# Three-kind attention on a changing ring of score banks

## What was changed

Three things change. Scores no longer have a bank for each head: they go round a ring of banks that is four banks at first, five from unit 8 and six from unit 32 (banks 6 and 7 join, bank 5 leaves), with changes behind that as result banks fall free; a score waits for the unit that last used its bank. The six items follow one another in blocks 2 to 7. Results are taken by halves of 512 columns, each as soon as its last values are in: the first global half after block 8, the second after block 16, then the local halves, the first dilated half after block 20. The reciprocal of a dilated half stays with ScalarE, as a logarithm and an exponential.

```diff
-def results_tensor(pe, k, n, first, proj=None):
-
-    nc, s = k.nc, k.s
-    for c in range(NCH):
+def results_tensor(pe, k, n, first, proj=None, halves=range(NCH)):
+
+    nc, s = k.nc, k.s
+    for c in halves:
         pe.wait_ge(s.g_y, n * NCH + c + 1)
         nc.tensor.matmul(bank(k, first + c), k.m.sumrow, k.g.y[:, CH * c:CH * c + CH], start=True, stop=True).then_inc(s.g_bc, 1)
...
+def half_scalar(act, k, n, first, pv, c):
+
+    nc, s = k.nc, k.s
+    act.wait_ge(s.g_pv, pv)
+    act.wait_ge(s.g_acc, n * NCH + c - 1)
+    nc.scalar.copy(k.g.y[:, CH * c:CH * c + CH], bank(k, first + c)).then_inc(s.g_y, 1)
+
+
+def half_inverse(act, k, n, first, inv, c):
+
+    nc, s = k.nc, k.s
+    half = k.g.rec[:, CH * c:CH * c + CH]
+    act.wait_ge(s.g_bc, n * NCH + c + 1)
+    nc.scalar.activation(half, bank(k, first + c), ACT.Ln).then_inc(s.g_norm, 1)
+    act.wait_ge(s.g_norm, inv + 1)
+    nc.scalar.activation(half, half, ACT.Exp, scale=-1.0).then_inc(s.g_norm, 1)
+
+
+def half_vector(dve, k, n, first, own, c, add):
+
+    nc, s = k.nc, k.s
+    half = slice(CH * c, CH * c + CH)
+    dve.wait_ge(s.g_bc, n * NCH + c + 1)
+    nc.vector.reciprocal(k.g.rec[:, half], bank(k, first + c)).then_inc(s.g_own, 1)
+    dve.wait_ge(s.g_own, own + 1)
+    out = k.g.t if add else k.g.acc
+    i = nc.vector.tensor_tensor(out[:, half], k.g.y[:, half], k.g.rec[:, half], ALU.mult)
+    if add:
         i.then_inc(s.g_own, 1)
-        dve.wait_ge(s.g_own, add)
-        i = nc.vector.tensor_tensor(k.g.acc[:, :], k.g.acc[:, :], k.g.t[:, :], ALU.add)
+        dve.wait_ge(s.g_own, own + 2)
+        i = nc.vector.tensor_tensor(k.g.acc[:, half], k.g.acc[:, half], k.g.t[:, half], ALU.add)
     i.then_inc(s.g_acc, 1)
...
-ITEMS = {2: "shift1", 4: "shift2", 6: "q", 8: "k", 10: "v", 12: "vd"}
+ITEMS = {2: "shift1", 3: "shift2", 4: "q", 5: "k", 6: "v", 7: "vd"}
+HALVES = [(0, 0, 8), (0, 1, 16), (1, 0, 17), (1, 1, 18), (2, 0, 20), (2, 1, 22)]
+
+
+def score_banks():
+
+    joins, leaves = {8: [5], 32: [6, 7], 76: [5], 84: [6]}, {32: [5], 64: [6], 68: [7], 80: [5]}
+    ring, last, out = [0, 1, 2, 3], {}, []
+    for u in range(MIX):
+        ring = [b for b in ring if b not in leaves.get(u, [])]
+        if u in joins:
+            last = {b: n for b, n in last.items() if b not in joins[u]}
+            ring = joins[u] + ring
+        b = ring.pop(0)
+        out.append((b, last.get(b)))
+        last[b] = u
+        ring.append(b)
+    return out
+
+
+SCORE_BANKS = score_banks()
...
-    rows, x, qa, to = headrows(unit.j), unit.x, k.g.qas[unit.kind], BANK * unit.j
+    rows, x, qa, to = headrows(unit.j), unit.x, k.g.qas[unit.kind], BANK * SCORE_BANKS[u][0]
...
-                if u >= GH:
-                    pe.wait_ge(s.g_exp, t.exp + u - 3)
+                free = SCORE_BANKS[u][1]
+                if free is not None:
+                    pe.wait_ge(s.g_exp, t.exp + free + 1)
+                elif u == 32:
+                    pe.wait_ge(s.grp_aug, t.max + 3)
+                    if new is not None:
+                        pe.wait_ge(s.g_vds, new.it + 1)
+                elif u == 76:
+                    pe.wait_ge(s.g_acc, t.norm * NCH + 2)
+                elif u == 84:
+                    pe.wait_ge(s.g_acc, t.norm * NCH + 3)
                 score(k, t, u)
             if block == 0:
                 maxima_tensor(k, t.kk, MAXIMA - 1, GH)
             if block == 1:
                 pe.wait_ge(s.g_max, t.it * REDUCED + REDUCED)
-            for kind in range(2):
-                if block == ENDS[kind] + 1:
-                    results_tensor(pe, k, t.norm + kind, RESULT_BANK[kind])
-            if block == ENDS[0] + 1:
-                pe.wait_ge(s.grp_aug, t.max + 3)
-                if new is not None:
-                    pe.wait_ge(s.g_vds, new.it + 1)
+            for kind, c, end in HALVES:
+                if block == end + 1:
+                    results_tensor(pe, k, t.norm + kind, RESULT_BANK[kind], halves=[c])
             if block == ENDS[1] + 1:
-                pe.wait_ge(s.g_acc, t.norm + 1)
+                pe.wait_ge(s.g_acc, t.norm * NCH + 1)
             for u in range(max(GH * block - GH, 0), GH * block):
+                if u == 80:
+                    pe.wait_ge(s.g_acc, t.norm * NCH + 2)
                 pe.wait_ge(s.g_exp, t.exp + u + 1)
                 value(k, t, u)
...
-    results_tensor(pe, k, t.norm + 2, RESULT_BANK[2])
-    pe.wait_ge(s.g_acc, t.norm + 2)
+    results_tensor(pe, k, t.norm + 2, RESULT_BANK[2], halves=[1])
+    pe.wait_ge(s.g_acc, t.norm * NCH + 4)
...
-            nc.scalar.activation(k.g.pr[u % 8][:, :], bank(k, u % GH), ACT.Exp).then_inc(s.g_exp, 1)
-            for kind in range(2):
-                if u == GH * ENDS[kind] + GH - 1:
-                    results_scalar(act, k, t.norm + kind, RESULT_BANK[kind], t.pv + GH * ENDS[kind])
-        results_scalar(act, k, t.norm + 2, RESULT_BANK[2], t.pv + MIX)
-        inverse_scalar(act, k, t.norm + 2, RESULT_BANK[2], t.inv + 2)
+            nc.scalar.activation(k.g.pr[u % 8][:, :], bank(k, SCORE_BANKS[u][0]), ACT.Exp).then_inc(s.g_exp, 1)
+            for kind, c, end in HALVES:
+                if u == GH * end + GH - 1:
+                    half_scalar(act, k, t.norm + kind, RESULT_BANK[kind], t.pv + GH * end, c)
+        half_inverse(act, k, t.norm + 2, RESULT_BANK[2], t.inv, 0)
+        half_scalar(act, k, t.norm + 2, RESULT_BANK[2], t.pv + MIX, 1)
+        half_inverse(act, k, t.norm + 2, RESULT_BANK[2], t.inv + 2, 1)
...
-        results_vector(dve, k, t.norm, RESULT_BANK[0], t.inv + 1)
-        results_vector(dve, k, t.norm + 1, RESULT_BANK[1], t.inv + 2, add=t.it + 1)
+        for kind, c, end in HALVES[:4]:
+            half_vector(dve, k, t.norm + kind, RESULT_BANK[kind], t.it * 6 + (c, 2 + 2 * c)[kind], c, kind == 1)
...
-        dve.wait_ge(s.g_norm, t.inv + 2 + (NCH + c + 1))
-        i = nc.vector.tensor_tensor(k.g.t[:, :].rearrange("p (m r) -> p r m", r=DIL)[:, 2 * c:2 * c + 2, :],
-                                    k.g.y[:, half].rearrange("p (r m) -> p r m", r=2),
-                                    k.g.rec[:, half].rearrange("p (r m) -> p r m", r=2), ALU.mult)
-    i.then_inc(s.g_acc, 1)
+        dve.wait_ge(s.g_norm, t.inv + 2 * (c + 1))
+        dve.wait_ge(s.g_acc, t.norm * NCH + 4)
+        nc.vector.tensor_tensor(k.g.t[:, :].rearrange("p (m r) -> p r m", r=DIL)[:, 2 * c:2 * c + 2, :],
+                                k.g.y[:, half].rearrange("p (r m) -> p r m", r=2),
+                                k.g.rec[:, half].rearrange("p (r m) -> p r m", r=2), ALU.mult).then_inc(s.g_acc, 1)
```

More of the change, by code:

```diff
@@ L1516, in results_tensor @@
     if proj is not None:
-        pe.wait_ge(s.g_acc, n + 1)
+        pe.wait_ge(s.g_acc, n * NCH + NCH)
         for c in range(NCH):
@@ L1524, in results_scalar @@
     act.wait_ge(s.g_pv, pv)
-    act.wait_ge(s.g_acc, n)
+    act.wait_ge(s.g_acc, n * NCH)
     for c in range(NCH):
@@ L1547, in last_vector @@
         dve.wait_ge(s.g_norm, p + (NCH + c + 1))
-        i = nc.vector.tensor_tensor(k.g.acc[:, half], k.g.y[:, half], k.g.rec[:, half], ALU.mult)
-    i.then_inc(s.g_acc, 1)
-def results_vector(dve, k, n, first, norm, add=None):
+        nc.vector.tensor_tensor(k.g.acc[:, half], k.g.y[:, half], k.g.rec[:, half], ALU.mult).then_inc(s.g_acc, 1)
+def half_scalar(act, k, n, first, pv, c):
     nc, s = k.nc, k.s
[L1555 to L1560, removed]
+    act.wait_ge(s.g_pv, pv)
[17 more added lines that the diff above has]
+    if add:
         i.then_inc(s.g_own, 1)
-        dve.wait_ge(s.g_own, add)
-        i = nc.vector.tensor_tensor(k.g.acc[:, :], k.g.acc[:, :], k.g.t[:, :], ALU.add)
+        dve.wait_ge(s.g_own, own + 2)
+        i = nc.vector.tensor_tensor(k.g.acc[:, half], k.g.acc[:, half], k.g.t[:, half], ALU.add)
     i.then_inc(s.g_acc, 1)
@@ L1718, in turn @@
     at = b * BCOL + PAD
-    return bundle(it=it, gi=a.gi + it, norm=a.first_norm + it * 3, inv=a.first_inv + it * (2 + 2 * NCH), max=a.first_max + it * 3,
+    return bundle(it=it, gi=a.gi + it, norm=a.first_norm + it * 3, inv=a.first_inv + it * 2 * NCH, max=a.first_max + it * 3,
                   exp=it * MIX, pv=a.first_pv + it * MIX, proj=a.first_proj + it, x=k.xn[:, at:at + T], resid=k.resid[:, at:at + T],
@@ L1886, in finish_tensor @@
     nc, s = k.nc, k.s
-    pe.wait_ge(s.g_acc, t.norm + 3)
+    pe.wait_ge(s.g_acc, t.norm * NCH + 6)
     for c in range(NCH):
@@ L2475, in plan @@
             n.norm += kinds * B * GROUPS
-            n.inv += (kinds - 1 + 2 * NCH) * B * GROUPS
+            n.inv += 2 * NCH * B * GROUPS
             n.pv += pv * B * GROUPS
```

## The program it belongs to

```python
# one layer of eight; x is (2, 1024, 128); H = 16 heads of DH = 8, WIN = 128, DIL = 4
x = x + _L1_attn_b_ref(_layernorm(x, axis=-1), L1_attn_b_w_qkv, L1_attn_b_w_out)

q, k, v = jnp.split(x @ w_qkv, 3, axis=-1)            # each to (b, s, H, DH)
s_loc = jnp.einsum('bnihd,bnjhd->bnhij', qw, kw) * scale     # windows of 128 tokens
p_loc = jax.nn.softmax(s_loc, axis=-1)
o_loc = jnp.einsum('bnhij,bnjhd->bnihd', p_loc, vw).reshape(b, s, H, DH)
s_dil = jnp.einsum('bighd,bjghd->bghij', qd, kd) * scale     # every fourth token
p_dil = jax.nn.softmax(s_dil, axis=-1)
o_dil = jnp.einsum('bghij,bjghd->bighd', p_dil, vd).reshape(b, s, H, DH)
s_glb = jnp.einsum('bihd,bjhd->bhij', q, k) * scale          # all tokens
p_glb = jax.nn.softmax(s_glb, axis=-1)
o_glb = jnp.einsum('bhij,bjhd->bihd', p_glb, v)
o = (o_loc + o_dil + o_glb) * (1.0 / 3.0)
return o.reshape(b, s, d) @ w_out
```

## Where the time went without the edit

| what | value |
|---|---|
| median time of 3 runs (range) | 7711.0 us (7710.5 to 7711.45) |
| the profiled execution: time / span | 7722.8 us / 7721.0 us |
| PE (TensorE) busy, share of the span | 6506.7 us, 84% |
| DVE (VectorE) busy | 4999.6 us, 65% |
| ACT (ScalarE) busy | 3263.0 us, 42% |
| exponentials of layer G (L1951), 704 | 366.7 us busy, 664.3 us idle before them |
| reciprocals of its results (L1556), 16 | 104.9 us busy, 6557 ns each |

### Profiler output for the unedited kernel

How to read it: one execution, slowest core, us unless ns; L and a number is a source line. 1 busy time by engine, 2 the same in 40 slices (tenths; PEclk the granted TensorE clock), 3 DMA queues, 4 the chain that set the end, 5 groups by cost and what they waited for, 6 DMA issues and landing times.

```text
span 7721.0 us, 222704 instructions
## 1 busy us (share of the span) xinstructions
PE 6506.7 (84%) x99776; PEld 4026.9 (52%) x99776; DVE 4999.6 (65%) x6160; ACT 3263.0 (42%) x4768; POOL 2485.7 (32%) x1722
## 2 busy tenths in 40 slices
PE   7879999999997657999999999677777679888886
PEld 2236666666663214666666666455555434444344
DVE  7878889999994447888888888222222144655631
ACT  7855556666563004556565555100101114334231
POOL 0035566666662225656656655000000000000000
PEclk8889999999998769999999999665656679889896
DMA  0011111111110001111111111000000100000001
GB/s 16 1 34 34 46 48 45 48 41 50 49 39 33 0 0 50 44 41 47 42 49 48 37 48 39 7 0 0 0 0 12 37 12 1 1 1 1 1 12 49
DMA packets 85134, 204.99 MB, mean 27 GB/s; under 512 B 17424, under 2 KB 42256, under 8 KB 81936
## 3 DMA queue, kind: packets, MB, share of 16 engines
q1 hardware_dynamic: 84240, 191.50, 8.4%
HBM read 64.56 MB, written 1.05 MB: 8 GB/s over the span
## 4 chain that ended last, share of the span: by engine, by line
PE 69%; DVE 16%; ACT 7%; issue 6%; POOL 1%; DMA 1%; DVEq 0%; POOLq 0%; SPq 0%; ACTq 0%
PE ps L690 13%; PE ps L738 9%; PE ps L787 4%; PE ps L1439 4%; PE ps L707 4%; PE ps L753 3%; PE ps L797 3%; PE ps L1767 2%; PE ps L776 2%; DVE g_kn L1930 2%; PE ps L721 2%; PE ps L1785 2%; DVE g_mcs L1930 2%; PE ps L2283 1%; PE ps L2313 1%
## 5 line engine op out<-in xcount | busy, mean ns | idle before, releaser
L646 POOL TENSOR_TENSOR b_sp<-b_raw,b_tab 128x512 f32<-128x512 f32 x768 | 1175.6, 1553 | 148.3 <-ACT b_raw L828 143.2
L690 PE MATMUL ps<-b_wqkv,b_xs 128*128 128x512 f32 x2304 | 1136.7, 616 | 20.2 <-DMA b_xs<-b_y 9.9
L738 PE MATMUL ps<-b_vp,b_pt 32*32 32x64 f32 x24576 | 730.6, 216 | 35.2 <-issue 26.3
L738 PE MATMUL ps<-b_v,b_pt 32*32 32x64 f32 x24576 | 723.7, 214 | 38.0 <-issue 38.0
L652 POOL TENSOR_TENSOR b_a<-b_a,b_inv 128x1024 f32<-128x1024 f32 x192 | 490.3, 2554 | 790.6 <-DVE b_a L1007 790.6
L738 PEld LDWEIGHTS ps<-b_vp,b_pt 32*32 32x32 f32 x24576 | 554.0, 105 | 332.8 <-issue 328.9
L940 DVE TENSOR_TENSOR b_a<-b_raw,b_tab 128x1024 f32<-128x1024 f32 x384 | 606.7, 1580 | 86.8 <-ACT b_raw L828 84.5
L1951 ACT ACTIVATE g_pr<-ps 128x512 f32<-128x512 f32 x704 | 366.7, 604 | 664.3 <-PE ps L1767 607.7
L690 PEld LDWEIGHTS ps<-b_wqkv,b_xs 128*128 128x128 f32 x2304 | 409.5, 191 | 436.7 <-issue 394.4
L828 ACT COPY b_raw<-ps 128x1024 f32<-128x1024 f32 x384 | 388.6, 1012 | 574.0 <-PE ps L690 572.5
L656 POOL TENSOR_TENSOR b_p<-b_p,b_st 128x512 f32<-128x512 f32 x384 | 448.9, 1169 | 504.6 <-DVE b_st L1034 504.2
(11 more groups left out here) (335 smaller groups left out, 12266.8 us busy)
## 6 DMA issues: line engine op xcount, KB each, us to landing
b_vp<-b_v SPq DMA_DIRECT2D x192, 384.0 KB, 3.5
b_vp<-b_v SPq DMA_DIRECT2D x192, 128.0 KB, 3.4
m_w<-in_wexp SPq DMA_DIRECT2D x32, 578.0 KB, 4.5
b_wqkv<-in_watt SPq DMA_DIRECT2D x12, 1536.0 KB, 7.8
b_xs<-b_y SPq DMA_DIRECT2D x384, 32.0 KB, 2.8
f_x<-b_y SPq DMA_DIRECT2D x96, 128.0 KB
b_wf<-in_wffn SPq DMA_DIRECT2D x12, 537.5 KB
b_wo<-in_watt SPq DMA_DIRECT2D x12, 512.0 KB, 4.9
```

What stands on the lines that cost most here:

```text
L646: m = nc.gpsimd.tensor_tensor(out[:, :, c, :], raw[:, :, 1 - c, :], sin, ALU.mult)
L690: m = nc.tensor.matmul(bank(k, at[name] + n), xs[:, :], k.b.wqkv[:, INNER * part + 512 * n:INNER * part + 512 * n + 512], start=True, stop ...
L738: m = nc.tensor.matmul(k.ps[rows, BANK * t.pv + 64 * head:BANK * t.pv + 64 * head + 64], pt[rows, head % 2, head // 2 % 4, c, :], v[rows, ...
```

## Expected

VectorE paces the unchanged maxima, TensorE the rest of a turn. Global blocks 4.5 us plus end 2.6 us give 7.1 us over seven turns, the last about 3: 53 us, less 5 for waits: 48 us, 7663 us (7646 to 7688).

## Measured

The kernel now needs 0.61% less time.

The changed kernel takes 7664.21 us (median of 4 runs, 7654.71 to 7672.17), the kernel before beside it 7710.75 us: a ratio of 0.9939, 95% interval 0.9922 to 0.9956, or 46.5 us less. The forecast was 7663 us.

A forecast was written before the change was run, and what follows sets the result against it.

The forecast's parts named there:

- each item starves ScalarE and so costs 1.2 us beside its own time: Global blocks: an item of 1.98 us idles ScalarE, and the block behind takes 2.26 us for scores instead of 1.07.
- the blocks behind the items run near 2.1 us on six banks: Global blocks behind the pressed items: with five or six banks they should run near 2.1 us.
- The sum for the global blocks, 4.5 us: Blocks 2 to 15 give back about 5.5 us, the first half's row sums take 1 us: 4.5 us a turn.
- halves shorten the end of a turn by 2.6 us: First local scores to next turn's second maximum: 31.4 us instead of 34.0, as TensorE is nearly full there.
- 25.2 us, as forecast: End of a turn: TensorE's 26.7 us from the first local scores, less 1.5 us estimated as waits.
- 6.2 was forecast: End of a turn: 6.2 us for the first maximum (1.14 us on TensorE) and the last multiplies behind it.
- a short wait for the last copy is all that is lost: Behind the six pressed items: exponentials are done when the next scores come; only a short wait, given no size, is lost.
- 7.1: Gain in us per turn: 4.5 us from the global blocks and 2.6 us from the end of the turn.
- the last turn, which has no projections, gives about 3 us: Last turn of the layer, without projections: a gain of about 3 us, against 7.1 us in the others.
- the sum by turns: Whole stage: seven turns of 7.1 us and the last of about 3 us give 53 us.
- The 5 us taken off for unseen waits: Whole kernel: some 5 us deducted from 53 us for waits that can't be seen, leaving 48 us.
- The feared way to slower: Three bank takeovers from half results: TensorE waits 4.5 us each, 13.5 us a turn, about 7762 us; slower had chance 0.04.

The follow-up runs named there:

- the ring alone: Kernel before with only the ring of four, five and six score banks added, items in blocks 2 to 12 and whole results kept: 7697.30 us, ratio 0.9976.
- the kernel whose banks join later: Changed kernel with banks 6 and 7 joining the ring at unit 36 instead of 32: 7649.36 us, ratio 0.9916 to the kernel before.
- the items apart: Changed kernel with items back in blocks 2, 4, 6, 8, 10, 12 and banks 6 and 7 joining at unit 56: 7662.19 us, ratio 0.9946.

## Afterwards

### Why the prediction of the time was right, and which of its steps missed

The main cause of the gain is that TensorE hardly waits for score banks any more in the global blocks. With four banks a score waits until the exponential four units earlier has read its bank, so TensorE can't run ahead of ScalarE, and one block in two took 2.3 us for its scores where 1.1 us is work, six blocks in each turn. With the six items (the shifts and projections that TensorE does between blocks) put next to each other and the ring of five and six banks, but whole results as before, the next turn's second maximum came 84.7 us after the first score, against 90.2 us before and 83.2 us with the full change: 5.5 of 7.0 us a turn. In whole time that kernel took 7668.6 us, with the kernel before at 7705.8 us in the same set of runs; the changed kernel took 7664.2 us, with the kernel before at 7710.75. Taking the results by halves brings the other 1.5 us of these seven turns, and more in the last one.

- **That each item starves ScalarE and so costs 1.2 us beside its own time: the size was right, the cause was not.** The 1.2 us fall on one block in two, whether items are near or not: the last turn, with two items, has six slow blocks like every other. Moving the items alone into neighbouring blocks made a turn 2.2 us shorter, since then six blocks have an item each, in which ScalarE catches up, and only four slow blocks remain. It did nothing for the last turn (83.1 us, as before).
- **That the blocks behind the items run near 2.1 us on six banks: right.** They take 2.17 us (4.34 us a pair, 5.33 before). With four banks all along, and all else changed, the turn was 3.3 us longer. The sum for the global blocks, 4.5 us, measured 4.0 us in the four turns without a fall of the clock and 3.0 us in the other three.
- **That halves shorten the end of a turn by 2.6 us, since TensorE is nearly full there: right.** It measured 2.9 us. From the first local scores to TensorE's first matmuls for the next turn's maxima pass 25.2 us, as forecast, and from there to the second maximum 5.8 us, where 6.2 was forecast. The reciprocals were a chain of 34 us in the trace before, yet running them early could save only what TensorE waited.
- **That a short wait for the last copy is all that is lost: right in kind, too small in cost.** TensorE waits 0.61 us for the copy of vd in each of the seven turns that make one. In three of them its granted clock falls behind that wait, and the turn is 1.03 us longer. The mean gain of these seven turns was 6.6 us, not 7.1. When the first four scores behind the projection used other banks, the wait and the falls were gone in all turns, and each turn took 82.5 us instead of 83.2 or 84.2.
- **That the last turn, which has no projections, gives about 3 us: the term that missed. It gave 8.0 us.** From its first local scores to its residual addition the chain of work before and after reads:

```profile
7380.68 2.75 PE ps L1772 x32
...
7416.76 0.70 DVE resid L2018
```

```profile
7318.96 2.75 PE ps L1810 x32
...
7350.51 0.70 DVE resid L2064
```

The first scores of this turn were at 7334.15 and 7275.87 us. Its global blocks got 3.4 us shorter, because its free blocks had the same waits as the others' and gain from the ring (4.34 against 5.33 us a pair where there are six banks, 4.8 where there are five), and its end 4.5 us, from 36.1 to 31.6 us. In the other turns the end gave 2.9 us; there VectorE reduces the next turn's first maximum, for 2.3 us, just ahead of the last multiplies, which is the likely reason, though no run takes it out. The forecast had tied the gain of the global blocks to the items, and so gave this turn little. But with four banks all along, and all else changed, the turn gave only 3.0 us, and with whole results, and all else changed, 3.6 us: the 8.0 us take both the ring and the halves, and neither depends on projections.

The two misses, the copy of vd and the last turn, nearly cancel, which is luck: one took 4 us from the sum and the other gave it 5. The stage got 53.5 us shorter, where the sum by turns had been 53 us. The 5 us taken off for unseen waits brought 48 us; the measured 46.5 us has an interval of 34 to 60 us, so the runs can't tell the two. The feared way to slower, TensorE standing still at three places for half a reciprocal, did not come: in the end of a turn the trace shows no wait of TensorE for a result half before the next turn's maxima.

The wait for a bank can't just be dropped. The Trainium skill, "PSUM — Partial Sum Buffer", section "PSUM bank collisions raise a hardware error", says that TensorE writing and ScalarE reading one bank in the same partitions at once is an error and that banks are to be guarded by semaphores. All kernels here keep the guard, so no run shows a collision; what the runs show is that a longer ring makes the guard come earlier, 1.35 us of scores for 2.33.

### What to carry to other kernels

When two engines are nearly balanced and hand banks to each other, count how far the one in front may run ahead: here a ring as deep as one block made it wait 1.2 us in every second block; one bank more took 0.5 us of that away, two banks 1.0 us. Short-lived work that holds banks may be put together early, so that its banks serve the long stretch behind it. Starting a long chain of operations early is worth only what the engine that sets the pace waited for it: here the chain filled some 34 us, and starting it early gave 2.9 us.

### What the runs showed of the hardware

TensorE's clock fell after a wait of only 0.61 us, and not each time. Windows of the changed kernel just behind that wait, in the second and in the third turn (us, busy us and instructions of PE, PEld, DVE, ACT and POOL, then the granted clock, DMA share and GB/s):

```profile
6516.20:6519.90 3.70, 3.39 (x24) 0.96 (x24) 0.00 (x0) 2.57 (x6) 0.00 (x0) 1.00 0.00 0
6648.30:6652.02 3.72, 3.71 (x16) 0.72 (x17) 0.00 (x0) 1.69 (x4) 0.00 (x0) 0.54 0.00 0
```

The clock is 1.00 in the second turn and 0.54, about the lower of TensorE's two levels (1.2 of 2.4 GHz), in the third; ahead of the wait TensorE had done the same dense blocks. The lower clock lasted through one block. The Trainium skill, "TensorE: Matmul & The Clock Gate", section "What's actually happening", says that the clock is gated by how busy TensorE has been lately and that activity releases it. The fall behind a wait agrees. The changed kernel with whole results has the same 0.61 us wait, and in two of its seven turns the clock was 0.54 behind it and the turn 1.4 us longer. The six kernels without this wait, the kernel before among them, show no fall at that place in any of their turns. With the ring alone the clock was 0.54 once, behind a wait of 1.06 us for the last maxima at the start of a turn, which took 1.6 us more. Why only some of these waits bring a fall, no run here tells.

The same two levels set the end of the maxima: the shifts ahead of a turn's first score take 2.05 us at a granted clock of 1.00 and up to 3.78 us at 0.50. In the kernel whose banks join later six of seven turns had the 2.05 us, in the changed kernel none had less than 2.58. Over the seven turns behind the first these shifts take 16.1 and 23.8 us, which is 7.7 of the 8.6 us by which the maxima differ. The missing wait alone does not bring it: with whole results, where the wait is kept, four of the seven turns have the 2.05 us, and with the items apart, where there is no such wait, none has (2.68 to 2.72 us). What does decide it, no run here tells.
